# Four graph-attention layers on eight cores: order of the first loads, centring on ScalarE, and products split around the tail's small steps

## What was changed

- The second half of graph 0's x is asked for right behind the first, ahead of two weight loads; the adjacency rows wait for it as before.
- ScalarE centres the first half of x, tile by tile and with the sign reversed (the Relu copy of layer 0's turned h reverses it again); VectorE did it in one instruction.
- ScalarE makes the first map's first two value tiles, which VectorE made; it also copies the score weights of layers 1 to 3 (`copy_wa_heads`).
- TensorE: the second piece of h is turned ahead of the first values; a batch of 5 warm-up matmuls is gone; `mean(1)` comes after three products of map 1, and `split_mean(1)` after the next rstd on GpSimd; the spreading of the empty columns stands between two parts of a product.
- In the tail, products are cut in two parts around `spread_max`, `source_row` and `values_half`, and VectorE makes the second tile of l3_a ahead of l2_b's first results.

```diff
@@ sync @@
             sp.dma_start(x[:, 0, 0:TH], x_h[0, :, 0:TH]).then_inc(x_in[0], 16)
+            sp.dma_start(x[:, 0, TH:], x_h[0, :, TH:]).then_inc(x_in_rest, 16)
             sp.dma_start(w_out[:, 0], w_out_h[:, 0]).then_inc(w_loaded, 16)
             sp.dma_start(w_wide[:, 0, 0:D], w_in_h[:, 0, :]).then_inc(w_loaded, 16)
-            sp.dma_start(x[:, 0, TH:], x_h[0, :, TH:]).then_inc(x_in_rest, 16)
@@ gpsimd @@
             split_mean(0)
+            inverse_root(1, 0)
             split_mean(1)
-            inverse_root(1, 0)
             split_weights(0)
@@ vector, first_norm @@
                 last.then_inc(first_moments, 1)
-                dve.wait_ge(first_moments, 1)
-                nc.vector.tensor_tensor(h[:, 0, 0:TH], x[:, 0, 0:TH], mom[:, 0, 0:TH, 0:1].to_broadcast([P, TH, D]),
-                                        ALU.subtract).then_inc(centred, 1)
                 row_stats(0, 0, 1)
...
-                    nc.vector.tensor_tensor(h[:, 0, lo:hi], x[:, 0, lo:hi], mom[:, 0, lo:hi, 0:1].to_broadcast([P, hi - lo, D]),
+                    nc.vector.tensor_tensor(h[:, 0, lo:hi], mom[:, 0, lo:hi, 0:1].to_broadcast([P, hi - lo, D]), x[:, 0, lo:hi],
                                             ALU.subtract).then_inc(centred, 1)
@@ vector, order @@
             tile(0, 0)
-            first_map_value(1)
             tile(0, 1)
...
             finish_masked(0)
-            copy_wa_heads()
             moments(1, 0)
...
             tile(l3_a, 0)
+            tile(l3_a, 1)
             finish_group(l2_b, range(EARLY_TARGETS[l2_b]))
-            tile(l3_a, 1)
@@ scalar @@
+            def first_centre():
+
+                act.wait_ge(first_moments, 1)
+                for it in range(TH):
+                    nc.scalar.activation(h[:, 0, it, :], x[:, 0, it, :], ACT.Identity, bias=mom[:, 0, it, 0:1],
+                                         scale=-1.0).then_inc(first_centred, 1)
...
+            first_centre()
             copy_ht_piece(0, 0, 0)
...
             exps(0)
+            first_map_values(0, 1)
             sign_adj(1)
             copy_first_row()
-            first_map_values(2, 4)
+            first_map_values(1, 4)
...
             copy_mean(0)
+            copy_ht_piece(0, 1, 0)
             sign_adj(4)
-            copy_ht_piece(0, 1, 0)
...
-            copy_mean(1)
             for half in range(2):
                 copy_empty(0, half)
             sign_adj(0)
             off_pieces(0, 4)
+            copy_wa_heads()
+            copy_mean(1)
@@ tensor @@
             keep_warm(5, warm_ps)
+            turn_piece(0, 0, TH)
             pe.wait_ge(wa_copied, 1)
             values_piece(0, 0)
-            turn_piece(0, 0, TH)
             turn_piece(0, 0, 6)
-            keep_warm(5, warm_ps)
             values_piece(0, TH)
...
-            mean(1)
-            products(0, 6)
+            products(0, 6, range(TH))
             for half in range(2):
                 spread_empty(0, half)
+            products(0, 6, range(TH, T))
             add_empty(0)
             products(0, T - 1)
             for k in range(3):
                 products(1, k)
+            mean(1)
...
             values_half(l2_b, 1)
+            products(l2_a, 4, range(2))
             spread_max(l2_b)
-            products(l2_a, 4)
+            products(l2_a, 4, range(2, T))
             source_row(l2_b)
...
+            products(l2_b, 4, range(early))
+            values_half(l3_a, 0)
+            turn_half(3, 0, 1)
+            late_products(l2_b, 4, 5)
+            products(l2_b, 5, range(2))
+            values_half(l3_a, 1)
+            products(l2_b, 5, range(2, early))
+            spread_max(l3_a)
+            late_products(l2_b, 5, 6)
+            products(l2_b, 6, range(3))
+            source_row(l3_a)
+            products(l2_b, 6, range(3, early))
+            mean(l3_a)
+            add_empty(l2_b)
...
+            values_half(l3_b, 1)
+            products(l3_a, 6, range(3))
+            spread_max(l3_b)
+            products(l3_a, 6, range(3, T))
+            source_row(l3_b)
+            mean(l3_b)
+            add_empty(l3_a)
+            products(l3_a, 7)
```

More of the change, by code:

```diff
@@ L56 @@
 QT = N // QUADS
-TURN_AT = 5
 WARM_UP = 34
@@ L153, in pieces_up_to, with centred_up_to @@
     return sum(len(pieces(e)) for e in range(l)) + [p[0] for p in pieces(l)].index(lo) + 1
+def centred_up_to(l, lo):
+    return pieces_up_to(l, lo) - 1
 def pieces_of(l):
@@ L343, in gat_stack @@
         stats_done, moments_done, var_ready, first_moments = sem("stats_done"), sem("moments"), sem("var_ready"), sem("first_moments")
-        centred, h_ready = sem("centred"), sem("h_ready")
+        first_centred, centred, h_ready = sem("first_centred"), sem("centred"), sem("h_ready")
         col_max_ready, drop_ready, args_ready = sem("col_max_rdy"), sem("drop_ready"), sem("args_ready")
-        top_ready, first_value, later_value = sem("top_ready"), sem("first_value"), sem("later_value")
+        top_ready, later_value = sem("top_ready"), sem("later_value")
         v_ready, head_v_ready, tile_ready = sem("v_ready"), sem("head_v_ready"), sem("tile_ready")
@@ L572, in make_mask @@
                 nc.vector.tensor_scalar(mask_gt[:, jt, :], mask_ne[:, jt, :], 0.0, None, ALU.max).then_inc(gt_made, 1)
[L574 to L578, removed]
             def make_base():
@@ L737, in scale_values @@
                 if m == 1:
-                    dve.wait_ge(later_value, T - 2)
+                    dve.wait_ge(later_value, T)
                 nc.vector.tensor_tensor(factor[:], v[:, par, :, D], rstd[:, l], ALU.mult).then_inc(factor_ready, 1)
+                if m == 0:
+                    return
                 dve.wait_ge(factor_ready, n + 1)
                 dve.wait_ge(v_copied, n + 1)
-                if m == 0:
-                    first_map_value(0)
-                    return
                 nc.vector.tensor_tensor(v[:, par, :, 0:D], v_raw[:], factor[:].unsqueeze(2).to_broadcast([P, T, D]),
                                         ALU.mult).then_inc(v_ready, 1)
-            def first_map_value(jt):
-                nc.vector.tensor_scalar(v[:, 0, jt, 0:D], v_raw[:, jt], factor[:, jt:jt + 1], None,
-                                        ALU.mult).then_inc(first_value, 1)
             def first_values():
@@ L1145, in copy_ht_piece @@
                 act.wait_ge(turned, pieces_up_to(l, lo))
-                nc.scalar.activation(h_t[:, b, lo * P:hi * P], turned_piece(layer, b, lo), ACT.Relu).then_inc(ht_ready, 1)
+                nc.scalar.activation(h_t[:, b, lo * P:hi * P], turned_piece(layer, b, lo), ACT.Relu,
+                                     scale=-1.0 if l == 0 else 1.0).then_inc(ht_ready, 1)
             def copy_ht(layer, b):
@@ L1154, in copy_wa, with copy_wa_heads @@
                 nc.scalar.activation(w_wide[:, 0, D:], wa_ps, ACT.Copy).then_inc(wa_copied, 1)
+            def copy_wa_heads():
+                act.wait_ge(wa_done, 2)
+                act.wait_ge(w_rest_loaded, 16)
+                act.wait_ge(acc_read, 2)
+                nc.scalar.activation(w_wide[:, 1:, D:], wa_rest_ps.rearrange("p (l t) -> p l t", t=2), ACT.Copy)
+                nc.scalar.activation(wa_heads[:], wa_heads_ps.rearrange("p (h t) -> p t h", t=2), ACT.Copy).then_inc(wa_copied, 1)
             def first_map_values(lo, hi):
@@ L1176, in copy_values @@
                 wait_for(act, v_ready, min(n - 1, B))
-                if n == 1:
-                    act.wait_ge(first_value, 2)
                 first, _, third = VALUE_BANKS[m]
@@ L1284, in add_base @@
                 act.wait_ge(stats_done, 2 * (norm_index(1, b) + 1))
-                act.wait_ge(centred, pieces_of(norm_index(1, b)))
+                act.wait_ge(centred, centred_up_to(norm_index(1, b), TH))
                 act.wait_ge(base_steps, 3)
@@ L1513, in turn_piece @@
                 l = norm_index(layer, b)
-                pe.wait_ge(centred, pieces_up_to(l, lo))
+                if (l, lo) != (0, 0):
+                    pe.wait_ge(centred, centred_up_to(l, lo))
                 dst = turned_piece(layer, b, lo)
                 for it in range(lo, dict(pieces(l))[lo]):
+                    if (l, lo) == (0, 0):
+                        pe.wait_ge(first_centred, it + 1)
                     last = nc.tensor.transpose(dst[:, (it - lo) * P:(it - lo + 1) * P], h[:, b, it, :], ident[:])
@@ L1634, in products @@
                 if m == 0:
[L1635 to L1638, removed]
+                    pe.wait_ge(later_value, k + 1)
                 if m in LATE_VALUES:
@@ L1956, in _ @@
             products(l2_a, 7)
[L1957 to L1974, removed]
+            early = EARLY_TARGETS[l2_b]
@@ new lines, in _ @@
+            for k in range(4):
+                products(l2_b, k)
+            pe.wait_ge(row_ready, 2 * row_step(l2_b))
+            turn_half(3, 0, 0)
+            products(l2_b, 4, range(early))
[8 more added lines that the diff above has]
```

(18 more changed lines are left out.)

## The computation

```python
def masked_layer(h, W, a):                 # layers 0, 2 and 3 (their small differences left out)
    Wh = h @ W                             # [B, N, 128], N = 1024
    e = leaky_relu((Wh @ a_src)[:, :, None] + (Wh @ a_dst)[:, None, :], 0.2)
    return softmax(where(adj > 0, e, very_negative)) @ Wh

for layer in range(4):
    h = maximum(layernorm(x), 0.0)
    x = x + attention[layer](h)            # layer 1: 8 heads, sigmoid, weighted sum of heads
                                           # layer 2: elu of the result
```

## Where the time went without the edit

| | before |
|---|---|
| time, median of 3 runs | 429.59 us (429.44 to 429.99) |
| the profiled execution's own time | 429.22 us |
| its span, slowest core | 427.3 us (cores 425.6 to 427.3) |
| TensorE busy | 412.9 us, 97% |
| VectorE busy | 370.8 us, 87% |
| ScalarE busy | 311.3 us, 73% |
| GpSimd busy | 65.3 us, 15% |

### Its profile

One profiled execution on the slowest core, in us unless ns is written; L12 is line 12 of the kernel. 1 busy time (PEld: TensorE's weight loads), 2 busy tenths in 40 slices (PEclk: granted clock), 3 DMA queues, 4 the chain that ended last, 5 costly groups with the idle time before them and its releaser, 6 DMA issues.

```text
span 427.3 us, 6811 instructions; the slowest of 8 cores (425.6 to 427.3 us)
## 1 busy us (share of the span) xinstructions
PE 412.9 (97%) x2511; PEld 266.8 (62%) x2511; DVE 370.8 (87%) x632; ACT 311.3 (73%) x492; POOL 65.3 (15%) x78
## 2 busy tenths in 40 slices
PE   7899999999999999999999999999999999999896
PEld 6898874445545445454554554555545589989896
DVE  4899999899889999686997999988999897869794
ACT  2757569599898999968799799998799315446230
POOL 2066150200000310000000200000500003415150
PEclk9999999999999999999999999999999999999999
DMA  5960023032020222304305033222210200000011
GB/s 149 278 204 2 2 35 121 0 98 67 33 100 1 100 68 80 106 5 143 86 15 149 2 98 107 42 98 67 82 52 4 95 2 2 0 2 2 2 50 51
DMA packets 10113, 27.78 MB, mean 65 GB/s; under 512 B 2400, under 2 KB 3168, under 8 KB 10080
## 3 DMA queue, kind: packets, MB, share of 16 engines
q1 hardware_dynamic: 9936, 27.34, 21.0%
q10 hardware_dynamic: 144, 0.01, 0.0%
HBM read 26.10 MB, written 1.25 MB: 64 GB/s over the span
## 4 chain that ended last, share of the span: by engine, by line
PE 75%; DVE 13%; issue 4%; DMA 1%; ACT 1%; SPq 0%; DVEq 0%
PE ps L1650 42%; PE ps L1658 15%; PE ps L1779 6%; DVE tiles L802 5%; PE ps L1742 3%; PE ps L1541 2%; PE ps L1763 2%; PE ps L1517 1%; DVE stats L600 1%; DVE work_t L905 1%; DMA scale_row<-scales_d 1%; PE ps L1573 1%; DVE x_all L828 1%; DVE work_t L908 1%; DVE x_all L927 1%
## 5 line engine op out<-in xcount | busy, mean ns | idle before, releaser
L1650 PE MATMUL ps<-tiles,v 128*128 128x512 f32 x512 | 227.8, 595 | 0.0
L802 DVE SCALAR_TENSOR_TENSOR tiles<-r_row,batch_cols,mask_gt 128x1024 f32<-128x1024 f32 x127 | 159.2, 1286 | 20.4 <-PE ps L1650 20.3
L1650 PEld LDWEIGHTS ps<-tiles,v 128*128 128x128 f32 x512 | 94.3, 190 | 106.8 <-issue 104.1
L1658 PE MATMUL ps<-v,tiles 128*128 128x129 f32 x768 | 92.0, 277 | 2.4 <-DVE tiles L802 1.8
L1658 PEld LDWEIGHTS ps<-v,tiles 128*128 128x128 f32 x768 | 88.2, 192 | 4.6 <-issue 4.3
L1329 ACT ACTIVATE sign<-r_row,batch_cols 128x1024 bf16<-128x1024 f32 x80 | 84.9, 1137 | 0.7 <-POOL weight_part L528 0.7
L489 POOL TENSOR_TENSOR rstd<-var_eps,minus_half 128x8 f32<-128x8 f32 x8 | 17.2, 2148 | 183.5 <-DVE var_eps L611 104.9
L1779 PEld LDWEIGHTS ps<-w_heads,work_t 128*128 128x128 f32 x256 | 30.7, 192 | 10.5 <-issue 9.5
L802 DVE SCALAR_TENSOR_TENSOR tiles<-r_row,q,mask_gt 128x1024 f32<-128x1024 f32 x28 | 36.2, 1313 | 0.5
L1364 ACT ACTIVATE z<-ps 128x1024 f32<-128x1024 f32 x15 | 15.3, 1020 | 25.8 <-issue 25.6
L1779 PE MATMUL ps<-w_heads,work_t 128*128 128x128 f32 x256 | 31.8, 277 | 1.5 <-DVE work_t L908 1.1
(11 more groups left out here) (183 smaller groups left out, 387.2 us busy)
## 6 DMA issues: line engine op xcount, KB each, us to landing
scale_row<-scales_d SPq DMA_DIRECT2D x16, 512.0 KB, 4.1
r_row<-row_exps_d SPq DMA_DIRECT2D x15, 512.0 KB, 5.0
tiles<-adj_t_in SPq DMA_DIRECT2D x7, 512.0 KB, 12.2
h_t<-row_exps_d SPq DMA_DIRECT2D x6, 512.0 KB, 6.8
scales_d<-scale_t SPq DMA_DIRECT2D x64, 1.0 KB
out<-x_all SPq DMA_DIRECT2D x4, 256.0 KB, 2.0
off<-w_out_in SPq DMA_DIRECT2D x1, 640.0 KB, 12.4
x_all<-x_in SPq DMA_DIRECT2D x2, 256.0 KB, 4.3
```

The costliest lines, as they stand in the source:

```text
L802: nc.vector.scalar_tensor_tensor(tiles[:, k, :], r_row[:, m % ROWS, :], q_j, mask[:, k, :], ALU.max, ALU.mult).then_inc(tile_ready, 1)
L1650: last = nc.tensor.matmul(acc_t(m, half), v[:, m % 2, k, 0:D], tiles[:, k, half * HALF:(half + 1) * HALF], start=(k == 0), stop=(k == T - 1))
L1658: last = nc.tensor.matmul(acc(m, it, 0, V1), tiles[:, k, it * P:(it + 1) * P], v[:, m % 2, k, 0:V1], start=new_bank, stop=(k == T - 1), sk ...
```

## Measured

New time over old: 0.9895, so faster.

| | before | after |
|---|---|---|
| time, median, measured side by side | 429.51 us | 425.31 us |
| ratio, with its 95% interval | | 0.9895 (0.9878 to 0.9913) |
| profiled execution: its time, its span | 429.22, 427.3 us | 424.55, 422.7 us |

What follows compares the result with a forecast made beforehand. TensorE was nearly always busy (97% of the span), so only its waits, or VectorE or ScalarE delaying it, could give time. 1.3 + 0.3 + 0.4 + 1.1 + 0.5 = 3.6 us, less new waits: 426.2 us (424.9 to 427.9).

Steps and rivals of the forecast that it cites:

- the tail: End of the kernel: covered waits for the column maximum, about 1.1 us, and an earlier first layer-3 row, 0.5 us more.
- the middle: TensorE's wait for the empty columns covered; only VectorE's 0.3 us and 0.15 us for weight copies count: 0.4 us.
- the start: Up to the first scores: second half of x sooner, scores 1.3 us earlier; VectorE sheds two value tiles, 0.3 us.
- TensorE's waits: Tail: three waits for the column maximum, 1.6 us together, covered by two to four product matmuls each: about 1.1 us.
- the earlier row of l3_a: Tail: first layer-3 map's row comes earlier; VectorE had stood 2.13 us before its first tile; counted as 0.5 us.
- The first step: Start: second half of x lands by about 5.5 us, values rather than rstd come last, scores 1.3 us earlier.
- VectorE sheds two value tiles: Start: VectorE no longer makes two value tiles of 0.3 us each, of which 0.3 us was counted.
- The wait of 0.32 us before graph 0's result: Middle: VectorE waited 0.32 us for the accumulation to end, and the next norm hangs on VectorE; 0.3 us counted.
- The two weight copies: Middle: weight copies moved to ScalarE, counted as 0.15 us.
- The head stage keeps all this: Head stage, behind the middle: bound by TensorE, it was to keep the whole gain of 0.4 us.
- The rival: ScalarE's small centrings and later weights delay first values, moved maxima the tail's exponents: 431 us; chance of slower 0.03.

## Review

### Why the prediction was right

The forecast was 426.2 us (424.9 to 427.9), the measured median 425.31 us. The mechanisms named were there, but most sizes were off: the tail and the middle gave twice their forecast, the start next to nothing. That the total came out within 1 us is in part luck, since the start's miss of 1.3 us or more offsets most of the tail's.

**The main cause is the tail**, the four masked maps l2_a, l2_b, l3_a and l3_b. The stretch from the last head's first projection to the end fell from 81.67 to 78.35 us, by 3.32 of the 4.21 us that the median core gained. With the tail's changes alone the kernel took 426.13 us against 428.73 us, ratio 0.9928 (0.9907 to 0.9950), and the stretch took 78.14 us, 3.53 us less. The forecast had 1.1 us for TensorE's waits and 0.5 us for VectorE's. The step that failed is the size of both terms, together short by half:

- TensorE's waits. The forecast took 1.6 us of waits for three column maxima, priced a product at 0.12 us, and counted 1.1 us. But each product leaves two matmul records (the two products put ahead of l2_b's maximum are four), so a product costs 0.22 to 0.24 us, and two to four of them cover what the profile showed as waits of 0.45 to 0.70 us. A fourth wait, 0.33 us for the Relu copy ahead of l3_a's second values, was left out. With TensorE's new order in l2_b alone, which fills 0.33 + 0.70 us of reported waits, TensorE's sums came 1.29 us earlier; with 0.45 and 0.60 us at the other two maxima that makes 2.3 us.
- VectorE. The forecast said that the earlier row of l3_a helps it, as it had stood 2.13 us before l3_a's first tile, and counted 0.5 us. It had also stood 0.91 us before l2_b's first result. TensorE's new order in l2_b alone brought the tile forward by 1.95 us, but the result by 1.29 us only, since it waits for TensorE's sums too (1.58 us instead of 0.91). With only VectorE's order changed, the second tile of l3_a ahead of l2_b's first results, the stretch fell by 0.96 us. With all of the tail's changes but the row three products later, the tile came 0.62 us later and the stretch was only 0.22 us longer, so about 0.4 us of the early row is slack.

**The start, to graph 1's first statistics, was forecast at 1.6 us, and the runs show no gain that stands out from one execution to the next.** The first step was right in size: scores 1.3 us earlier, with the values and not rstd coming last. The first tile starts 1.22 us earlier in the median (13.84 to 12.62 us; 0.26 to 1.72 us by core), and the values hold the scores. The Trainium skill (DMA: Bandwidth & Descriptors, Queues, rings and completion order) says that each DMA engine takes descriptors in the order of their ring. The trace agrees: on the slowest core the half asked for second is used from 4.70 us and, asked for fourth, from 7.34 us. The step that failed is "VectorE sheds two value tiles, of which I count 0.3 us". ScalarE makes them ahead of the adjacency signs that VectorE needs next, and VectorE waits 0.66 and 0.35 us for them: from the first tile to graph 1's statistics it takes 5.92 us on every core, 4.79 us at best before. So the lead of 1.22 us shrinks to 0.3 us between these two executions (18.84 and 18.54 us in the median), and even that seems to be the luck of the profile before. In it three cores also waited 0.26 to 0.78 us for an adjacency row; four kernels that differ from it only in the tail had the statistics at 18.16 to 18.48 us. With the start's changes alone there was no gain at all: 428.85 against 428.77 us, ratio 1.0004 (0.9995 to 1.0014). Late first tiles of single cores, 14.8 to 15.3 us, occur in kernels with either order of the loads.

**The middle, from there to the first centring of layer 1, was forecast at 0.4 us and gave 0.80 us** on six of the eight cores (26.75 to 25.95 us), and 1.2 and 1.0 us on the two that had been later before. The forecast had two parts. The wait of 0.32 us before graph 0's result is gone, with 0.08 us more, as the result's first instruction now starts before the last tile's record ends. The two weight copies, counted at 0.15 us, gave 0.04 us: from that first instruction to the next statistics it took 2.57 us with them and 2.53 us without. The missing part is three of VectorE's tiles, which took 4.01 us before and 3.67 us after, and ended 0.38 us earlier. In the kernel before, GpSimd's split of the mean, from 35.9 to 42.8 us, lay beside them; it now comes behind the next rstd. The Trainium skill (SBUF — State Buffer, SBUF: two separate sides) says that a VectorE instruction with two inputs in SBUF and a GpSimd instruction that reads SBUF take turns on one port pair, each holding it for the whole instruction. The trace agrees as far as both engines' instructions are longer side by side: one step of the split took 1.45 us beside a tile and 0.60 us beside short instructions. No run moved the split alone, so this cause is argued and not shown.

**"The head stage keeps all this" was nearly right.** It is bound by TensorE, 285.60 us on nearly all cores before; after, the median is 285.81 us and three cores lost 0.54 to 0.95 us. On the slowest core VectorE waited for the spread scale row, which waits the profile before doesn't have (VectorE's waits after, core 7):

```profile
DVE work_t L890 <- DMA scale_row<-scales_d: 0.8, 2, 0.4
DVE work_t L890 <- issue: 0.7, 1, 0.7
```

On this core that row took 5.3 us from issue to landing in the median after, 4.1 us before. The landing time doesn't settle it, as another core had a median of 5.1 us without a loss. The change isn't needed for such losses: with TensorE's new order in l2_b alone, which lies behind this stage, four cores lost 0.27 to 0.84 us in the same way (median 285.74 us). With the start's changes alone the stage was longer on every core (median 286.22 us), 0.33 us of it at one place that the whole change doesn't show; with the order of the loads alone it was not (285.61 us). What brings these losses is open.

**The rival**, that ScalarE's small centrings and later weights would delay the values, and moved maxima the tail, to 431 us: half of it took place. ScalarE's new work takes 1.1 us back, but by the value tiles and not by the centrings. Weights were late with the order of the loads alone (up to 0.94 us, on five cores), and in the whole change by 0.34 us on one core. This cancelled the start, and reached nothing more. The tail's exponents were not delayed.

### What to carry to other kernels

Where two engines take turns, price a filled wait on both: the engine whose wait is filled comes early by all of it, and the other must have work in the right order to use the lead. A step handed to an engine with idle time is not free when it stands ahead of something that a third instruction waits for; look at what comes next in that engine's order, not at its busy share. Read landmarks on every core, and in more than one execution, before sizing a gain at the start: the slowest core's delay may be the luck of one load.

### What the runs showed of the hardware that was not expected

- Asked for fourth, the second half of x is in use after 6.15 to 7.84 us on the eight cores of one execution and after 5.56 to 7.84 us over five; asked for second, after 4.67 to 5.18 us in one and 4.64 to 6.26 us over three. The first tile doesn't follow it closely: its spread over the cores was 1.58 us before, 0.71 us in the whole change and 2.60 us with the start's changes alone.
- One elu instruction of VectorE, 128x512 in fp32, took 0.94 us in the kernel before and 0.69 us where only VectorE's order was changed, on all eight cores; three tile instructions took 4.01 and 3.67 us. The slow elu lay beside a two-input addition of GpSimd, the fast one beside an operation of GpSimd with one input; the slow tiles lay beside its split of the mean, the fast ones beside none. Nothing was run to isolate it.
